# Attention inside a macaron block: where the query, key and value projections of the next head pair stand in TensorE's order

### What is the reference?

```python
x = x + 0.5 * ffn(layernorm(x))          # silu(x Wg) * (x Wu), then Wd
x = x + attn(layernorm(x))
x = x + 0.5 * ffn(layernorm(x))

def attn(x):                             # b = 4, n = 1024, 16 heads of 64
    h = silu(x @ W1.T + b1) @ W2.T + b2
    q, k, v = split(h @ Wg.T + bg)       # each reshaped to (b, heads, n, 64)
    dots = einsum('bhid,bhjd->bhij', q, k) * 64 ** -0.5
    dots = where(j >= i + 64, -inf, dots)
    attn = softmax(dots)
    out = einsum('bhij,bhjd->bhid', attn, v)
    return out @ Wo.T + bo
```

### What was edited?

The job table gives v0 to step 0 and v1 to step 1; k0, k1, q0 and q1 stay in steps 2, 4, 5 and 6. TensorE makes the value projections where a step's job stood (behind the first two groups of transposes), and the query and key projections as the last thing in their step. ScalarE evicts a query or key projection at the start of the next step, VectorE in the next step behind the row maxima (before: both in the same step, VectorE as the last thing of it). ScalarE's one-time wait for stores of the staged rows (`h_stored`) moves from step 1 to step 3 of the first turn.

```diff
--- before.py
+++ after.py
@@ -69,7 +69,9 @@
 
     OUTPUTS = {6: "o0", 0: "o1", 2: "o2", 4: "o3"}
 
-    JOBS = {1: "v0", 2: "k0", 3: "v1", 4: "k1", 5: "q0", 6: "q1"}
+
+    JOBS = {0: "v0", 1: "v1", 2: "k0", 4: "k1", 5: "q0", 6: "q1"}
+    AT_END = {c for c, job in JOBS.items() if job[0] in "kq"}
     FIRST = {"k0": 4, "k1": 5, "q0": 6, "q1": 3}
     JOB_ORDER = list(JOBS.values())
 
@@ -564,6 +566,9 @@
                 ti, tc = back(i, c, T_LAG)
                 turning = carry or c >= T_LAG
                 mine = [g for g in range(groups[tc]) if turning and taker(tc, g) == 0]
+                job = JOBS.get(c - 1, "none")
+                if job[0] in "kq" and runs(job, carry, more):
+                    queries_keys(job, job_turn(job, i), 1 - r if job_turn(job, 0) else r)
                 for g in mine:
                     if g < 2:
                         take(tc, g, ti)
@@ -573,16 +578,13 @@
                         if g >= 2:
                             take(tc, g, ti)
                     attention_out(ATTEND_AT[c], i if c >= PV_LAG else i - 1)
-                job = JOBS.get(c, "none")
-                if job[0] in "kq" and runs(job, carry, more):
-                    queries_keys(job, job_turn(job, i), 1 - r if job_turn(job, 0) else r)
                 if c not in ATTEND_AT or not (carry or c >= PV_LAG):
                     for g in mine:
                         if g >= 2:
                             take(tc, g, ti)
 
             for c in range(STEPS):
-                if c == 1:
+                if c == 3:
                     for k in range(2):
                         act.wait_ge(h_stored[k], 16 * CHUNKS)
                 step(c, 0, 0, carry=False)
@@ -776,6 +778,9 @@
                 ti, tc = back(i, c, T_LAG)
                 turning = carry or c >= T_LAG
                 row_max(c, i)
+                job = JOBS.get(c - 1, "none")
+                if job[0] in "kq":
+                    evict(job, i, r, carry, more)
                 for g in range(groups[tc]):
                     if turning and taker(tc, g) == 1:
                         take(tc, g, ti)
@@ -785,8 +790,6 @@
                 invert(c, i)
                 if c in OUTPUTS:
                     evict(OUTPUTS[c], i, r, carry, more)
-                if job[0] in "kq":
-                    evict(job, i, r, carry, more)
 
             queries_keys_low("q0", 0, 0, FIRST["q0"])
             queries_keys_low("q1", 0, 0, FIRST["q1"])
@@ -1020,11 +1023,9 @@
                 turning = carry or c >= T_LAG
                 attending = c in ATTEND_AT and (carry or c >= PV_LAG)
 
-                score(c, i, r)
-                if turning:
-                    turns_of(tc, ti, (0, 1))
-                job = JOBS.get(c, "none")
-                if c in JOBS and runs(job, carry, more):
+                def run_job():
+
+                    job = JOBS[c]
                     k = JOB_ORDER.index(job)
                     earlier = [name for name in JOB_ORDER[:k] if runs(name, carry, more)]
                     name, t = (earlier[-1], i) if earlier else (JOB_ORDER[-1], i - 1)
@@ -1032,6 +1033,13 @@
                     if not carry and k == 0:
                         done(pe, pa.h, "h", CHUNKS - 1)
                     project(job, job_turn(job, i), 1 - r if job_turn(job, 0) else r)
+
+                given = c in JOBS and runs(JOBS[c], carry, more)
+                score(c, i, r)
+                if turning:
+                    turns_of(tc, ti, (0, 1))
+                if given and c not in AT_END:
+                    run_job()
                 if turning and attending:
                     turns_of(tc, ti, (2, 3))
                 if attending:
@@ -1040,6 +1048,8 @@
                     output(OUTPUTS[c], job_turn(OUTPUTS[c], i))
                 if turning and not attending:
                     turns_of(tc, ti, (2, 3))
+                if given and c in AT_END:
+                    run_job()
 
             pe.wait_ge(pa.x1.sem, pa.x1.after("x", CHUNKS - 1))
             for c in range(STEPS):
```

### What did one profiled run look like?

The page is one execution under the profiler, slowest core; times in us unless marked ns, Lnnn a source line. Parts: engine busy times, 40 slices in busy tenths (PEclk is TensorE's granted clock), DMA queues, the critical chain, the costliest instruction groups (busy, mean ns, idle before and its releaser), DMA issues.

```text
span 1326.3 us, 35410 instructions
## 1 busy us (share of the span) xinstructions
PE 1263.1 (95%) x11374; PEld 1003.3 (76%) x11374; DVE 935.0 (70%) x2120; ACT 846.8 (64%) x1896; POOL 1156.3 (87%) x1090
## 2 busy tenths in 40 slices
PE   4987999999999999999999999999999999999988
PEld 3765777777777777777777777777777777777777
DVE  4866776777776777777776776777776777776755
ACT  3455666667666666666666666666666667666632
POOL 6837899999999999999999999999999999999983
PEclk9998999999999999999999999999999999999999
DMA  4231122112211111112112211111111112110001
GB/s 138 114 119 61 64 66 65 42 61 64 64 64 64 64 59 32 62 64 64 41 62 64 64 64 64 64 59 32 62 64 64 42 61 64 64 64 7 8 17 48
DMA packets 80961, 80.22 MB, mean 60 GB/s; under 512 B 38049, under 2 KB 65314, under 8 KB 80930
## 3 DMA queue, kind: packets, MB, share of 16 engines
q1 hardware_dynamic: 80930, 79.82, 18.5%
HBM read 47.13 MB, written 8.39 MB: 42 GB/s over the span
## 4 chain that ended last, share of the span: by engine, by line
PE 68%; issue 13%; DVE 9%; ACT 5%; POOL 2%; SPq 1%; DVEq 1%; DMA 1%; ACTq 0%; POOLq 0%
PE banks L986 18%; PE banks L1003 15%; PE banks L964 15%; PE banks L890 5%; DVE negmax L729 5%; PE banks L944 3%; PE banks L855 3%; PE banks L1008 3%; ACT probs L545 2%; DVE banks L724 2%; PE banks L885 2%; PE banks L847 2%; PE banks L848 2%; ACT qt L467 2%; POOL probs L448 1%
## 5 line engine op out<-in xcount | busy, mean ns | idle before, releaser
L448 POOL TENSOR_SCALAR probs<-probs,recips 128x256 f32<-128x256 f32 (+7 forms) x512 | 882.1, 1726 | 106.2 <-DVE recips L734 106.1
L545 ACT ACTIVATE probs<-banks,negmax 128x320 f32<-128x320 f32 (+7 forms) x512 | 399.9, 788 | 66.7 <-DVE negmax L729 56.9
L553 ACT ACTIVATE probst<-banks 128x512 f32<-128x512 f32 (+2 forms) x512 | 266.0, 545 | 276.1 <-PE banks L986 276.1
L729 DVE TENSOR_REDUCE negmax<-banks 128x1 f32<-128x320 f32 (+7 forms) x512 | 393.9, 811 | 32.0 <-PE banks L964 4.2
L986 PE MATMUL banks<-ident,probs 128*128 128x128 f32 x2304 | 331.2, 280 | 1.9 <-DVE probst L741 1.3
L964 PE MATMUL banks<-kt,qt 64*128 64x512 f32 (+4 forms) x2496 | 302.1, 368 | 32.4 <-ACT probs L545 32.4
L986 PEld LDWEIGHTS banks<-ident,probs 128*128 128x128 f32 x2304 | 250.6, 141 | 82.3 <-issue 74.6
L1003 PE MATMUL banks<-probst,vs 128*64 128x128 f32 (+1 forms) x3328 | 279.8, 319 | 0.1
L964 PEld LDWEIGHTS banks<-kt,qt 64*128 64x128 f32 x2496 | 191.9, 186 | 95.0 <-ACT probs L545 52.0
L1003 PEld LDWEIGHTS banks<-probst,vs 128*64 128x64 f32 x3328 | 202.5, 137 | 72.4 <-issue 22.8
L450 POOL TENSOR_SCALAR ends<-probs,recips 128x64 f32<-128x64 f32 x448 | 198.6, 443 | 0.0
(11 more groups left out here) (71 smaller groups left out, 1039.5 us busy)
## 6 DMA issues: line engine op xcount, KB each, us to landing
xth<-h_split SPq DMA_DIRECT2D x62, 512.0 KB, 4.1
hslot<-h_sb SPq DMA_DIRECT2D x32, 512.0 KB, 3.1
wsplit<-w_split SPq DMA_DIRECT2D x31, 256.0 KB, 4.5
vh<-vs SPq DMA_DIRECT2D x64, 112.0 KB, 2.3
h_split<-qt SPq DMA_DIRECT2D x16, 256.0 KB, 2.2
w_split<-kt SPq DMA_DIRECT2D x4, 512.0 KB, 3.8
wslot<-in_wqkvt SPq DMA_DIRECT2D x32, 64.0 KB, 2.5
y<-xres SPq DMA_DIRECT2D x8, 256.0 KB, 2.3
```

The lines of the kernel that those rows point to most:

```text
L448: last = nc.gpsimd.tensor_scalar(here, here, recips[:, c, h:h + 1], None, ALU.mult)
L545: nc.scalar.activation(probs[c][:, h, :], src, ACT.Exp, bias=negmax[:, c, h:h + 1], accum_out=sums[:, c, h:h + 1]).then_inc(exped.sem, 1)
L553: nc.scalar.activation(probst[c // 2 % 2][:, 4 * g:4 * g + w, c % 2 * P:(c % 2 + 1) * P], banks[:, TRANSPOSED[g % 2], 0:w * P].rearrange(" ...
L729: nc.vector.tensor_reduce(negmax[:, c, h:h + 1], rows[:, h, 0:hi], AX.X, ALU.max, negate=True).then_inc(maxed.sem, 1)
```

### What were the times without the change?

| | |
|---|---|
| time, median of 3 runs | 1325.9 us (1325.73 to 1326.67) |
| the profiled execution's own time | 1328.12 us |
| span of its profile | 1326.3 us |
| PE (TensorE matmul) busy | 1263.1 us (95%) |
| PEld (weight load, overlaps PE) busy | 1003.3 us (76%) |
| POOL (GpSimd) busy | 1156.3 us (87%) |
| DVE (VectorE) busy | 935.0 us (70%) |
| ACT (ScalarE) busy | 846.8 us (64%) |
| mean granted TensorE clock | 0.994 |

### What was predicted before the run?

TensorE was taken to bound the loop. Terms of +0.3 us (+0.9 - 0.6) and +0.1 us were summed as +0.35 us in each of 31 turns, +11 us, giving 1337 us, between 1325 and 1343.

### Did it help?

New time over old: 1.0134, so slower.

| | before | after |
|---|---|---|
| time, median (both timed again together) | 1326.3 us | 1343.4 us (1342.4 to 1348.3) |
| ratio | | 1.0134, 95% interval 1.0113 to 1.0155 |
| the profiled execution's own time | 1328.12 us | 1343.12 us |
| span of the profile | 1326.3 us | 1341.3 us |
| PE busy | 1263.1 us | 1269.3 us |

The account below looks back on a forecast made before the run.

Parts of the forecast that it names:

- the value projection is taken out of a step that waits anyway and put into one that is full: Step 3 loses its 1.08 us value projection, its wait growing from 0.24 to about 0.65 us; step 0 pays about 0.9 us.
- the late k0 eviction shortens the chain in step 3: Step 3, VectorE: without the 0.74 us k0 eviction ahead of the mask, step 4's scores come 0.6 us sooner after step 3's.
- The net of these two: Steps 0 and 3: +0.9 us for the moved projection, -0.6 us for the shorter chain, +0.3 us per turn.
- stay full: Steps 1, 2, 4, 5 and 7 on TensorE: claimed to stay full, with no term of their own in the sum.
- q1 waits for q0's eviction: End of step 6: q1's projection waits for VectorE's q0 eviction behind the maxima, ending near 639.2 against 639.12; adds 0.1 us.
- little returns: Step 6: with q0's eviction gone ahead of the mask, exponentials still wait for ScalarE's transpose copies, until 637.41 against 637.51.
- The forecast's way to a faster kernel: The 0.48 us idle ahead of step 7 vanishes: a turn changes by -0.2 us, kernel 1320 us; chance of faster 0.17.

### Why the direction was right and the size was not

The change was forecast to cost 0.35 us in each of 31 turns, 1337 us with 1343 us as the upper bound. It took 1343.4 us (ratio 1.0134, 1.0113 to 1.0155), because a turn grew by 0.60 us.

**The main cause.** Of the 0.60 us, 0.48 us come from k1, q0 and q1 standing at the end of their steps with late evictions: 0.27 us since the same projections cost TensorE more there (steps 4 and 5), 0.22 us since q1's projection waits for the eviction of q0 (step 6). With these three moved alone the kernel took 1341.5 us, against 1325.7 us for the kernel before on the same chip. The moved value projections and k0 together are worth 0.13 us a turn (1329.9 us). Each step pays its own bill, and the two parts add up.

**Right: the value projection is taken out of a step that waits anyway and put into one that is full.** TensorE's projection in step 3 filled time in which the exponentials weren't ready. With the value projections moved alone, step 3 kept its 5.92 us with a wait of 1.3 us for ScalarE, step 0 grew from 2.66 to 3.42 us, and the kernel took 1350.9 us.

**Right: the late k0 eviction shortens the chain in step 3.** It was forecast to bring step 4's scores 0.6 us nearer to step 3's and to leave 0.65 us of wait; measured are 0.67 and 0.65 us. VectorE after the change, in step 3, whose scores start at 625.97: the mask at 627.12 follows the addition of the output directly, and k0 comes behind the maxima.

```profile
626.78 0.42 DVE L761 TENSOR_TENSOR xres<-banks,xres 128x256 f32 x1
627.12 0.49 DVE L726 TENSOR_TENSOR banks<-banks,mask 128x128 f32<-128x128 f32 x2
627.73 2.22 DVE L731 TENSOR_REDUCE negmax<-banks 128x1 f32<-128x960 f32 x2
629.87 0.74 DVE L675 SCALAR_TENSOR_TENSOR kt<-banks,bslot,kt 128x512 fp32r<-128x512 f32 x1
```

The net of these two was forecast at +0.3 us; it is 3.42 - 2.66 = +0.76 us in step 0, -0.67 us in step 3 and +0.02 us in step 2, about +0.1 us. This term was too large: both of its parts were a little off in the same direction. The value projection itself took the 0.9 us forecast for it (0.89 us from its first weight load to the next row's), but the output product behind it then took 0.45 us in place of 0.59 us; why is not shown.

**Wrong: steps 4 and 5 were counted as unchanged, as steps that "stay full".** A matmul was priced the same wherever it stands, and this term was put at nothing. Step 4 grew by 0.08 us and step 5 by 0.19 us with no wait in them. Behind the product with the values the q0 projection makes one more change of tile shape (128\*64 to 128\*128 to 64\*128), and the longer gap, 0.36 us, now stands in front of the scores: four gaps of 1.06 us together, where there were three of 0.89 us. In step 4 the gap ahead of the next scores grows in the same way, from 0.17 to 0.36 us, and the rest of the step gives back 0.11 us. Among it are the four weight loads of the output product, 0.64 us right behind the projection and 0.53 us without it; how the rest of the step divides is not shown. In step 4 before:

```profile
626.90 0.53 PEld L890 LDWEIGHTS banks<-xth,wsplit 128*128 128x128 f32 x3
627.48 0.64 PEld L944 LDWEIGHTS banks<-wo_sb,attn 128*128 128x128 f32 x4
628.04 0.91 PEld L986 LDWEIGHTS banks<-ident,probs 128*128 128x128 f32 x8
629.11 0.97 PEld L964 LDWEIGHTS banks<-kt,qt 64*128 64x128 f32 x12 [0.17 <-issue]
```

and after:

```profile
632.65 0.53 PEld L947 LDWEIGHTS banks<-wo_sb,attn 128*128 128x128 f32 x4
633.24 0.86 PEld L989 LDWEIGHTS banks<-ident,probs 128*128 128x128 f32 x8
634.06 0.53 PEld L893 LDWEIGHTS banks<-xth,wsplit 128*128 128x128 f32 x3
634.96 0.97 PEld L967 LDWEIGHTS banks<-kt,qt 64*128 64x128 f32 x12 [0.36 <-issue]
```

With q0 projected inside step 5 again and k1 as before, the two steps were back at 3.69 and 5.27 us and the kernel took 1336.8 us. So the place of the projections is shown as the cause by runs; that it works through the changes of tile shape is read from the weight loads. The Trainium skill, TensorEngine Tiling (Array Packing), section Tiling Modes, says that "Changing tiling mode (not just tile) drains the TensorE"; the trace agrees, with 0.17 to 0.36 us in step 5 without a weight load at each change and none where the transposes and the projection share a shape.

**Half right: q1 waits for q0's eviction.** The wait was foreseen, with 0.1 us as its price; step 6 grew by 0.22 us. In the full change VectorE ends q0's eviction 4.0 us after the start of step 6's scores, as forecast (638.5 less 634.4 is 4.1 us). The projection behind it was taken as 0.7 us; between the transposes and the output product before it took 0.78 us (636.48 to 637.26), and at the end of the step, from its start to the next scores it is 645.37 - 644.47 = 0.90 us, with the gap of 0.36 us at the change of shape once more. So 4.0 us, 0.05 us and 0.90 us make a step of 4.95 us.

```profile
640.53 0.69 ACT L469 ACTIVATE qt<-banks,bslot 128x512 fp32r<-128x512 f32 x1 [0.49 <-PE banks L893]
642.34 1.09 ACT L555 ACTIVATE probst<-banks 128x512 f32<-128x512 f32 x2 [1.12 <-PE banks L989]
643.31 0.75 ACT L547 ACTIVATE probs<-banks,negmax 128x576 f32<-128x576 f32 x1
```

```profile
642.34 1.42 DVE L731 TENSOR_REDUCE negmax<-banks 128x1 f32<-128x576 f32 x2
643.68 0.74 DVE L675 SCALAR_TENSOR_TENSOR qt<-banks,bslot,qt 128x512 fp32r<-128x512 f32 x1
```

These are ScalarE and VectorE in step 6 of the full change. ScalarE had its half of q0 at 641.2 us; VectorE's half waited for the maxima, until 643.68 us.

**Wrong: "little returns" in step 6, since the exponentials were held by the copies of transposes.** The exponentials start 643.31 - 640.42 = 2.89 us after the scores now, and started 637.51 - 634.39 = 3.12 us after them before. In the rows an instruction of ScalarE starts about 0.1 us before the one ahead of it ends (the copies end at 643.43, the exponentials start at 643.31), which the forecast didn't subtract: 0.1 us of the 0.2. That the maxima had held them until then is read from VectorE's rows before, where the maxima of both heads run from 636.72 to 638.14, so that the first head's, as half of that, are through near 637.4. So about 0.22 us had become free; the wait of q1 hid it. With VectorE evicting q0 at the start of step 6 and nothing else changed, the step was 4.50 us, against 4.72 before and 4.95 after the change, and the kernel took 1329.9 us. Although q0's eviction stands ahead of the mask there as it did before the change, it comes sooner: ScalarE starts its half 0.1 us after the step's scores (634.92 less 634.82), where it was 0.4 us before (634.79 less 634.39). The forecast's way to a faster kernel (all of the 0.48 us ahead of step 7's scores recovered) thus had something in it, but less than half of that, and the wait for q0 stood in front of it.

TensorE and VectorE in step 6 before the change:

```profile
634.39 1.30 PE L964 MATMUL banks<-kt,qt 64*128 64x64 f32 x12
```

```profile
636.17 0.42 DVE L724 TENSOR_TENSOR banks<-banks,mask 128x256 f32<-128x256 f32 x1
636.72 1.42 DVE L729 TENSOR_REDUCE negmax<-banks 128x1 f32<-128x576 f32 x2
```

**The sum.** Forecast: +0.3 (values and k0), +0.1 (q1's wait), 0 for the other late projections: +0.35 us (the terms as written add up to 0.4). Measured: +0.1, +0.22, and +0.27 us in steps 4 and 5: +0.60 us. The first term was 0.2 us too high, which by luck hid part of the miss in the others. The term that was missing is what a projection costs at the end of a step, +0.27 us in steps 4 and 5; the term that was too small is q1's wait, +0.22 us for 0.1.

### What carries over to other kernels?

Before work is moved between the stages of a loop that is full on one engine, ask of each stage whether that engine or a chain through others sets its length: work taken out of a chain-bound stage is worth nothing, work put into a full one is paid. A late projection in a shared bank makes the next one wait for its eviction, so look where the evicting engine has that eviction in its own order. On TensorE price a matmul by its neighbours: read the gaps of the weight loads, where changes of tile shape show, and not only the idle time of matmuls.

### What did the runs show of the hardware?

Changes of tile shape leave no idle time in the rows of matmuls, only in those of weight loads: 0.17 us behind matmuls of 128 columns, and 0.36 us behind the projection's and the scores' matmuls of 512 columns. Behind scores whose last matmuls have 192, 320 and 448 columns (steps 0, 4 and 2) the gap was 0.10, 0.20 and 0.30 us. The same three matmuls of a projection cost 0.89 us between the product with the values and the scores (639.53 to 640.42), 0.90 us between the transposes and the scores (644.47 to 645.37), and 0.78 us between the transposes and the output product before (636.48 to 637.26). Inside step 5, between the transposes and the product with the values, they cost 0.89 us as well (631.18 to 632.07), and there the late place costs a fourth gap, 0.17 us, ahead of them. I had not expected that the place alone is worth a tenth of a microsecond or two.
